# Value products of the first token tiles taken apart and set between the transposes

## The edit

The load of token tile 3 moves behind the two halves of the first value weights. The first pair's values are computed tile by tile (`first_values`), each tile in one or two stretches between transposes; for tile 0 the twelve products come in the order of their operands' readiness. GpSimd makes the low part of the first half of the value weights and of the first key weights, VectorE that of the second half. VectorE's statistics are taken singly and ahead of low parts, tile 6 is normalised by ScalarE and tile 7 by VectorE. The first keys' products are cut into chunks with the transposes of tiles 6 and 7 between. The fill ahead of tiles 2 and 3 (the last two entries of `AWAIT`) goes.

```diff
-AWAIT = 10, 2, 1, 6
+AWAIT = 10, 2
+
+
+FIRST_TERMS = ([(0, 0, 0), (0, 0, 1), (1, 0, 0), (1, 0, 1), (0, 0, 2), (0, 0, 3), (1, 0, 2), (1, 0, 3), (0, 1, 0), (0, 1, 1), (0, 1, 2),
+                (0, 1, 3)], [(a, b, c) for a, b in ((0, 0), (0, 1), (1, 0)) for c in range(C)])
 LAST = HEADS - 1
 
 
@@ -60,9 +64,9 @@
 EARLY = (("V", 0, 0), ("V", 0, 1), ("K", 0, 0), ("Q", 0, 0), ("K", 0, 1))
 
 
-VECTOR_NORMS, SCALAR_NORMS = (0, 1, 2, 3, 6), (4, 5, 7)
-
-VARIANCES = ((0, 1), (1, 1), (2, 1), (3, 1), (4, 2), (6, 2))
+VECTOR_NORMS, SCALAR_NORMS = (0, 1, 2, 3, 7), (4, 5, 6)
+
+VARIANCES = tuple((n, 1) for n in range(KT))
 
 
 ABS_ORDER = [MC + m for m in range(MC)] + [2 * MC + m for m in range(MC)] + list(range(MC))
@@ -513,11 +517,11 @@
             def load_first_v(half):
                 sp.dma_start(raw_v[:, v_half(half)], wv[0, :, v_half(half)]).then_inc(s_v0_in[half], 16)
 
-            for n in range(4):
+            for n in range(3):
                 load_x(n)
             for half in range(2):
                 load_first_v(half)
-            for n in range(4, 6):
+            for n in range(3, 6):
                 load_x(n)
             load_first_kq(0)
             for n in range(6, KT):
@@ -618,11 +622,25 @@
                 nc.gpsimd.tensor_tensor(w_v[:, pair % 2, 1, :], raw_v[:, :], f32(w_v[:, pair % 2, 0, :]), ALU.subtract
                                         ).then_inc(s_v, 1)
 
+            def first_v_lo():
+                pool.wait_ge(s_v0_hi, 1)
+                nc.gpsimd.tensor_tensor(w_v[:, 0, 1, v_half(0)], raw_v[:, v_half(0)], f32(w_v[:, 0, 0, v_half(0)]),
+                                        ALU.subtract).then_inc(s_v0[0], 1)
+
+            def first_k_lo():
+                pool.wait_ge(s_kq0_hi, 1)
+                nc.gpsimd.tensor_tensor(w_kqo[:, 0, 1, 0:D], raw_kqo[:, 0:D], f32(w_kqo[:, 0, 0, 0:D]), ALU.subtract
+                                        ).then_inc(s_k0, 1)
+
             for n, count in VARIANCES:
                 x_rstd_of(n, count)
                 for k in range(n, n + count):
                     if k in SCALAR_NORMS:
                         x_shift_of(k)
+                if n == 2:
+                    first_v_lo()
+                elif n == 4:
+                    first_k_lo()
             first_q_lo()
             kq_lo(1)
             v_lo(1)
@@ -712,20 +730,21 @@
                                      ).then_inc(s_kq0_hi, 1)
 
             x_hi(0)
+            first_v_hi(0)
             x_hi(1)
+            first_v_hi(1)
             x_hi(2)
-            first_v_hi(0)
-            first_v_hi(1)
+            first_kq_hi(0)
+            result_hi(("V", 0, 0))
             x_hi(3)
-            first_kq_hi(0)
             x_norm(4)
             x_norm(5)
-            result_hi(("V", 0, 0))
-            x_norm(7)
             x_hi(4)
+            x_norm(6)
             first_kq_hi(1)
-            for n in range(5, KT):
-                x_hi(n)
+            x_hi(5)
+            x_hi(6)
+            x_hi(7)
             kq_hi(1)
             result_hi(("V", 0, 1))
             result_hi(("K", 0, 0))
@@ -816,15 +835,10 @@
                 nc.vector.tensor_scalar(xin[:, n, :], xin[:, n, :], x_mv[:, 2 * n:2 * n + 1], x_rstd[:, n:n + 1], ALU.subtract,
                                         ALU.mult).then_inc(s_xn0, 1)
 
-            def first_v_lo(half):
-                dve.wait_ge(s_v0_hi, half + 1)
-                nc.vector.tensor_tensor(w_v[:, 0, 1, v_half(half)], raw_v[:, v_half(half)], f32(w_v[:, 0, 0, v_half(half)]),
-                                        ALU.subtract).then_inc(s_v0[half], 1)
-
-            def first_k_lo():
-                dve.wait_ge(s_kq0_hi, 1)
-                nc.vector.tensor_tensor(w_kqo[:, 0, 1, 0:D], raw_kqo[:, 0:D], f32(w_kqo[:, 0, 0, 0:D]), ALU.subtract
-                                        ).then_inc(s_k0, 1)
+            def first_v_lo():
+                dve.wait_ge(s_v0_hi, 2)
+                nc.vector.tensor_tensor(w_v[:, 0, 1, v_half(1)], raw_v[:, v_half(1)], f32(w_v[:, 0, 0, v_half(1)]),
+                                        ALU.subtract).then_inc(s_v0[1], 1)
 
             def x_lo(n):
                 dve.wait_ge(s_xhi, n + 1)
@@ -914,20 +928,22 @@
             early_norm(1)
             x_lo(0)
             early_norm(2)
+            x_lo(1)
+            first_v_lo()
             x_statistics(3, 1)
-            x_lo(1)
             x_lo(2)
+            x_statistics(4, 1)
             early_norm(3)
-            first_v_lo(0)
-            first_v_lo(1)
-            x_statistics(4, 2)
+            x_statistics(5, 1)
+            x_statistics(6, 1)
             x_lo(3)
-            x_statistics(6, 2)
-            early_norm(6)
+            x_statistics(7, 1)
+            x_lo(4)
+            early_norm(7)
+            x_lo(5)
             result_lo(("V", 0, 0))
-            first_k_lo()
-            for n in range(4, KT):
-                x_lo(n)
+            x_lo(6)
+            x_lo(7)
             result_lo(("V", 0, 1))
             result_lo(("K", 0, 0))
             result_lo(("Q", 0, 0))
@@ -1106,16 +1122,17 @@
 
                     pe.wait_ge(s_acc_free, done(RING[at - 2]))
 
-            def keys(op):
+            def keys(op, chunks=range(C)):
                 head, half = op[1], op[2]
-                if op in RING:
+                if op in RING and 0 in chunks:
                     take_turn(op)
-                for c in range(C):
+                for c in chunks:
                     for n, (a, b) in enumerate(TERMS):
                         ins = nc.tensor.matmul(bank(op)[:, :], w_kqo[:, head % 2, a, c * E:(c + 1) * E],
                                                xnt[:, b, c, half_of(half)], start=(c == 0 and n == 0),
                                                stop=(c == C - 1 and n == 2))
-                ins.then_inc(s_acc, 1)
+                if C - 1 in chunks:
+                    ins.then_inc(s_acc, 1)
 
             def queries(op):
                 head = op[1]
@@ -1145,18 +1162,28 @@
                     ins.then_inc(s_acc, 1)
                     return
                 for k in key_tiles:
-                    if pair == 0:
-
-                        pe.wait_ge(s_xlo, 2 * part + k + 1)
                     for c in range(C):
-                        if op == ("V", 0, 0) and k == 0 and c % (C // 2) == 0:
-
-                            pe.wait_ge(s_v0[c // (C // 2)], 1)
                         for n, (a, b) in enumerate(TERMS):
                             ins = nc.tensor.matmul(bank(op)[:, k * 2 * E:(k + 1) * 2 * E], xnt[:, a, c, q_tile(2 * part + k)],
                                                    w_v[:, pair % 2, b, c * 2 * E:(c + 1) * 2 * E],
                                                    start=(c == 0 and n == 0), stop=(c == C - 1 and n == 2))
                 if 1 in key_tiles:
+                    ins.then_inc(s_acc, 1)
+
+            def first_values(tile, first=0, last=3 * C):
+
+                part, k = tile // 2, tile % 2
+                op = ("V", 0, part)
+                for n, (a, b, c) in list(enumerate(FIRST_TERMS[tile > 0]))[first:last]:
+                    half = c // (C // 2)
+                    pe.wait_ge((s_xhi, s_xlo)[a], tile + 1)
+                    if tile == 0 and b:
+                        pe.wait_ge(s_v0[half], 1)
+                    elif tile == 0:
+                        pe.wait_ge(s_v0_hi, half + 1)
+                    ins = nc.tensor.matmul(bank(op)[:, k * 2 * E:(k + 1) * 2 * E], xnt[:, a, c, q_tile(tile)],
+                                           w_v[:, 0, b, c * 2 * E:(c + 1) * 2 * E], start=(n == 0), stop=(n == 3 * C - 1))
+                if k == 1 and last == 3 * C:
                     ins.then_inc(s_acc, 1)
 
             def scores(h, tile):
@@ -1299,15 +1326,26 @@
                     ins.then_inc(s_x1t, 1)
 
 
-            for n in range(4):
+            for n in range(2):
                 keep_busy(AWAIT[n])
                 x_transpose(n)
-            values(("V", 0, 0))
-            values(("V", 0, 1))
-            for n in range(4, KT):
-                x_transpose(n)
+            first_values(0, 0, C)
+            x_transpose(2)
+            first_values(0, C)
+            first_values(1)
+            first_values(2, 0, 2 * C)
+            x_transpose(3)
+            first_values(2, 2 * C)
+            first_values(3, 0, 2 * C)
+            x_transpose(4)
+            first_values(3, 2 * C)
+            x_transpose(5)
             pe.wait_ge(s_k0, 1)
-            keys(("K", 0, 0))
+            keys(("K", 0, 0), range(0, 1))
+            x_transpose(6)
+            keys(("K", 0, 0), range(1, 2))
+            x_transpose(7)
+            keys(("K", 0, 0), range(2, C))
             pe.wait_ge(s_kq, 1)
             pe.wait_ge(s_xlo, KT)
             queries(("Q", 0, 0))
```

## The computation

```python
def attention(x, W_Q, W_K, W_V, W_O):        # x 2 x 1024 x 512, 16 heads of 128, float32
    q = jnp.einsum('bsd,hed->bhse', x, W_Q)
    k = jnp.einsum('bsd,hed->bhse', x, W_K)
    v = jnp.einsum('bsd,hed->bhse', x, W_V)
    scores = jnp.einsum('bhse,bhme->bhsm', q, k) * scale
    scores = jnp.where(causal, -1e9, scores)
    z = jnp.einsum('bhsm,bhme->bhse', softmax(scores), v)
    return jnp.einsum('bhse,hde->bsd', z, W_O)
...
def ffn(x, w1, w3, w2):                       # hidden 1365, weights cut to -s, 0, s
    g = silu(x @ w1q.T) * (x @ w3q.T)
    return g @ w2q.T
...
x = x + layernorm(attention(layernorm(x), ...))
x = x + layernorm(ffn(layernorm(x), ...))
```

## Baseline

| what | value |
|---|---|
| time, median of 3 | 356.82 us |
| the profiled execution's own time | 357.32 us |
| its span, slowest core | 355.5 us (cores 354.4 to 355.5) |
| granted TensorE clock, by core | 0.995 to 0.999 |
| busy: TensorE | 343.9 us (97%) |
| busy: VectorE, ScalarE, GpSimd | 262.2, 159.0, 92.8 us |
| chain that ended last | TensorE 91%, VectorE 4%, DMA 2%, ScalarE 1% |

### One profiled run, no edit

One profiled execution on the slowest core, in us unless ns is written; L12 is line 12 of the kernel. 1 busy time (PEld: TensorE's weight loads), 2 busy tenths in 40 slices (PEclk: granted clock), 3 DMA queues, 4 the chain that ended last, 5 costly groups with the idle time before them and its releaser, 6 DMA issues.

```text
span 355.5 us, 5280 instructions; the slowest of 8 cores (354.4 to 355.5 us)
## 1 busy us (share of the span) xinstructions
PE 343.9 (97%) x1984; PEld 299.6 (84%) x1984; DVE 262.2 (74%) x562; ACT 159.0 (45%) x334; POOL 92.8 (26%) x80
## 2 busy tenths in 40 slices
PE   5899999999999999999999999999999999999993
PEld 5798889888888898889888898898888978978882
DVE  5964496989762677875879678767797578778993
ACT  2484572456362363663432636453626335333320
POOL 3362841244222042412240312242401201211001
PEclk9999999999999999999999999999999999999998
DMA  7987365121862020223130011320110300920001
GB/s 171 308 255 247 92 215 199 59 75 46 221 227 86 0 66 32 83 59 91 60 88 2 29 61 59 90 88 1 34 56 2 89 0 3 248 109 0 0 2 59
DMA packets 9097, 32.13 MB, mean 90 GB/s; under 512 B 1136, under 2 KB 1264, under 8 KB 8304
## 3 DMA queue, kind: packets, MB, share of 16 engines
q1 hardware_dynamic: 9072, 31.79, 29.5%
HBM read 31.26 MB, written 0.52 MB: 89 GB/s over the span
## 4 chain that ended last, share of the span: by engine, by line
PE 91%; DVE 4%; DMA 2%; ACT 1%; issue 1%; POOL 0%; SPq 0%; POOLq 0%; DVEq 0%
PE score L1115 12%; PE accum L1115 12%; PE accum L1141 9%; PE score L1178 9%; PE accum L1127 6%; PE tp L1244 4%; PE tp L1196 4%; PE score L1380 4%; PE accum L1156 3%; PE accum L1287 3%; PE tp L1287 3%; PE tp L1246 2%; PE accum L1217 2%; PE accum L1408 2%; PE score L1217 2%; DMA ternary_f<-x 2%
## 5 line engine op out<-in xcount | busy, mean ns | idle before, releaser
L608 POOL TENSOR_TENSOR w_kqo<-raw_kqo,w_kqo 128x512 fp32r<-128x512 f32 x16 | 20.7, 1296 | 144.7 <-ACT w_kqo L685 144.7
L745 ACT ACTIVATE probs<-score,small 128x512 f32<-128x512 f32 x48 | 32.8, 686 | 55.5 <-DVE small L944 39.4
L1115 PE MATMUL score<-tokens,w_kqo 128*128 128x512 f32 x192 | 47.6, 397 | 0.0
L1115 PE MATMUL accum<-tokens,w_kqo 128*128 128x512 f32 x192 | 46.3, 390 | 0.0
L1115 PEld LDWEIGHTS accum<-tokens,w_kqo 128*128 128x128 f32 x192 | 36.0, 188 | 7.5
L1115 PEld LDWEIGHTS score<-tokens,w_kqo 128*128 128x128 f32 x192 | 35.1, 188 | 6.9
L598 POOL TENSOR_TENSOR w_kqo<-raw_kqo,w_kqo 128x1024 fp32r<-128x1024 f32 x14 | 33.6, 2400 | 13.5 <-ACT w_kqo L681 13.5
L1178 PE MATMUL score<-keys,qt 128*128 128x512 f32 x144 | 36.5, 396 | 0.3 <-DVE qt L838 0.2
L1141 PE MATMUL accum<-w_v,tokens 128*128 128x512 f32 x144 | 33.5, 391 | 0.0
L1178 PEld LDWEIGHTS score<-keys,qt 128*128 128x128 f32 x144 | 26.2, 188 | 6.7 <-DVE qt L838 0.7
L1141 PEld LDWEIGHTS accum<-w_v,tokens 128*128 128x128 f32 x144 | 26.8, 188 | 5.5
(11 more groups left out here) (163 smaller groups left out, 748.7 us busy)
## 6 DMA issues: line engine op xcount, KB each, us to landing
raw_kqo<-wkqo SPq DMA_DIRECT2D x14, 512.0 KB, 3.7
ternary_f<-w SPq DMA_DIRECT2D x2, 2816.0 KB, 13.2
raw_kqo<-wkqo SPq DMA_DIRECT2D x18, 256.0 KB, 2.7
raw_v<-wv SPq DMA_DIRECT2D x7, 512.0 KB, 3.5
ternary_f<-x SPq DMA_DIRECT2D x8, 256.0 KB, 6.8
ternary_f<-w SPq DMA_DIRECT2D x1, 1536.0 KB, 10.2
tokens_f<-w SPq DMA_DIRECT2D x1, 1536.0 KB, 9.9
ternary_f<-w SPq DMA_DIRECT2D x1, 1280.0 KB, 8.7
```

Source lines behind the costliest of these rows:

```text
L608: nc.gpsimd.tensor_tensor(w_kqo[:, n % 2, 1, 2 * D:3 * D], raw_kqo[:, 2 * D:3 * D], f32(w_kqo[:, n % 2, 0, 2 * D:3 * D]), ALU.subtract).th ...
L745: nc.scalar.activation(probs[:, PLACES[n]:PLACES[n] + HALF], score[n][:, :], ACT.Exp, bias=negmax[:, t:t + 1], scale=1.0 if n == 1 else -1 ...
L1115: ins = nc.tensor.matmul(bank(op)[:, :], w_kqo[:, head % 2, a, c * E:(c + 1) * E], xnt[:, b, c, half_of(half)], start=(c == 0 and n == 0), ...
```

## A guess before measuring

The prediction took the head up to the first keys as the path, with tiles five to seven setting the pace; the last key product at 23.0 us against 24.1 gave 356.8 - 1.1 = 355.7 us, range 354.8 to 356.7 us.

## Timing with the edit

New time over old: 1.0024, so close to no change.

The changed kernel takes 357.96 us (median of 20 runs, 357.57 to 359.04) against 357.05 us for the kernel before on the same chip: ratio 1.0024, 95% interval 1.0016 to 1.0032. The forecast was 355.7 us.

What follows compares the result with a forecast made beforehand.

Steps and rivals of the forecast that it cites:

- Early products of token tile 0: Head, value products: tile 0's run at 9.8 to 12.2 us, tile 1's end at 13.6, tiles 2 and 3's about 17.7.
- the first term of the sum: End of the first values in the head: about 17.7 us against 19.6 before, of which about 0.8 us comes back later.
- GpSimd's row: Head, tiles 4 to 6: single statistics and rsqrts on GpSimd, which also carries two low parts; tiles five to seven set the pace.
- a wait of about 1 us for tile 5: Head, TensorE: it was expected to idle about 1 us until tile 5 is ready.
- forecast of 23.0 us for the end of the keys: Head, last key product: ends at about 23.0 us against 24.1 before, 1.1 us gained.
- The way to the slower side that the prediction named: Head: low key half (1.30 us) before tile 5's rsqrt, last transposes over 1 us later, queries wait; 357.2 us, slower 0.08.
- No wait between the keys and the queries: Head, keys to queries: no wait counted in the forecast; queries waiting for the last low part only in the slower case.
- What the head gains reaches the end nearly whole: Behind the first keys: work unchanged and TensorE filled, so the head's 1.1 us should reach the end nearly whole.

## Afterwards

### Why the prediction was wrong

The forecast was 355.7 us, 1.1 us less than before; the kernel took 357.96 us against 357.05, ratio 1.0024. The main cause of the outcome is what GpSimd was given to do ahead of a link of the chain: the low part of the first key weights (1.29 us) was put in front of tile 5's reciprocal deviation, which three more transposes and the queries hang on. With that one part made by VectorE again, in a stretch where it idled for 2.03 us, the kernel took 356.34 us against 356.83 for the kernel before, and the queries started at 22.25 us (mean of the eight cores) instead of 23.66. In the changed kernel, in the three runs with low parts back on VectorE and in the one with four waits added, the queries start 5.75 to 5.80 us behind the start of tile 5's norm, on every core; so what delays that norm delays them. A second cause, smaller than the 1.41 us that the key part makes at the queries, lies 220 us later: 0.39 us in head 12, which hang on the length of VectorE's program.

- **Early products of token tile 0: the start right, the rest too early.** I put their start at 9.8 us; it was 9.13 us on the slowest core and 8.75 us on the mean, 4.25 us sooner than before. But TensorE then idled for 1.12 us until tile 2 was normalised, and tile 0's products ended at 12.75 us instead of 12.2, tile 1's at 14.18 instead of 13.6, tile 3's at 18.39 instead of 17.7, all on the slowest core. So the first term of the sum, 1.9 us gained by the end of the values (19.6 - 17.7), was mis-sized: on the mean of the cores it was 0.76 us (18.99 before, 18.23 after, with two cores whose granted clock was 1.2 GHz for part of the way). It is not what decided: with four satisfied waits more on VectorE the values ended at 17.80 us on the mean, and the keys still at 23.24 instead of 23.27. The start is lead and not yet gain: TensorE runs through its products in one stretch later or in pieces earlier, and what counts is when the last tile has come through.
- **GpSimd's row: seen, but never added up.** This is the step that failed. The prediction had GpSimd carry two low parts among the deviations and expected a wait of about 1 us for tile 5; the wait was 0.95 us on the slowest core. But its forecast of 23.0 us for the end of the keys rests on no duration of the deviations of tiles 5 to 7. On GpSimd a tile costs 1.31 us (17.20 to 18.51 us from tile 5's first to tile 6's first instruction: 0.22, 0.57 and 0.26 us with gaps between), and the row ran from 14.42 to 20.71 us with no gap above 0.13 us. The end of the keys, put at 23.0 us, came at 23.84 us on the slowest core, and on the mean of the cores at 23.27 us against 23.49 before: of the 1.1 us gained there by the forecast 0.22 us were left. The key part's 1.29 us was the part of the row that could leave it: without it tile 5's norm started at 17.16 us instead of 18.47, and the keys ended at 21.86 us on the mean.
- **The way to the slower side that the prediction named was this one** (the key part ahead of tile 5's deviation, the last transposes more than 1 us later, the queries waiting for the last low part), priced at 357.2 us. It was held for the unlikely case (slower 0.08), without a sum of GpSimd's row that could have told the two apart. Even this price was low: by the measured ratio it would be 357.7 us (356.82 x 1.0024), and the 0.39 us in head 12 were not in it.
- **No wait between the keys and the queries: wrong.** The forecast put this wait at nothing, without a reason, and named it only on the way to the slower side. The queries need the low part of tile 7, which VectorE makes behind the low part of a value bank (0.68 us) that had stood ready since 14.82 us. TensorE waited 0.39 or 0.40 us on all eight cores. With that part made in VectorE's idle stretch the wait is 0.07 us and the queries start at 23.15 us, yet TensorE still waits 0.93 us for tile 5, and the kernel took 357.69 us against 356.77 for the kernel before: this is the smaller term (0.51 us at the queries, against 1.41 for the key part).
- **"What the head gains reaches the end nearly whole": right for what hangs on the schedule, wrong for one thing.** From the queries to head 12 it takes 220.65 us before and 220.73 after. But in head 12 VectorE stands idle for 0.50 us between two row maxima, where it was 0.14 us before, and the way from there to head 15 takes 51.91 us instead of 51.52. It hangs on how long VectorE's program is: moving two low parts to GpSimd made it 636 instructions long instead of 638. With two instructions of waiting added far ahead, 638 again, the way is 51.57 us; with one low part back, 637, 51.56 and 51.55; with another instruction moved but 636 in all, 51.89. That rules the changed schedule out. Why a place in the program costs some 0.35 us is argued and not shown: a block of VectorE's instructions that ends there fits, since two instructions shift it, and since an 8 KiB packet of the instruction queue shifts with it (it starts 2.02 to 2.35 us behind head 12's first scores with 637 or 638 instructions, 3.94 to 4.23 us with 636). The Trainium skill (Runtime: NRT & Kernel Launch, "Instruction fetch mechanics") says that each engine's instructions come in blocks over a queue of its own and that crossing into the next costs little, mostly hidden. By that rule, these 0.35 us are a crossing that fell where nothing hid it; the traces show the packet move, but not which engine fetched it or that VectorE waited for it.
- **One core's trace against another's.** The prediction took its start from the slowest core before, whose queries start at 23.94 us; the mean is 23.33 us. The cores of one run differ by 1.1 us in that moment, in the order in which the load of token tile 2 had landed (5.41 us on the core whose queries start at 22.86 us, 7.67 us on the one at 23.94), and a gain of 1.1 us cannot be read as the distance between a forecast and one of them. The trace before is also on the slow side: the last instruction at 354.91 us on the mean of its cores, against 354.61 us over 30 runs on the chip of the experiments.

The sum from the traces, changed kernel against the kernel before: 0.33 us lost at the queries, 0.39 us in head 12, 0.06 us between and behind them, 0.78 us in all; the times say 0.91 us (357.96 - 357.05). With the key part alone put back, the lead at the queries is 1.08 us by the traces (23.33 - 22.25), as much as the prediction had forecast for the whole change, but the likeness is luck: the times gained 0.49 us (356.34 against 356.83, ratio 0.9988, 0.9975 to 1.0002), and 0.30 us of the rest is the slow trace before. With all low parts back on VectorE the kernel took 356.30 us, ratio 0.9981 (0.9971 to 0.9991). So even the mended change is worth about half of the 1.1 us. Between the two runs that have the value halves on VectorE and the short way through head 12, the key part alone makes 1.60 us at the queries (23.87 and 22.27) and 1.10 us in time (357.40 and 356.30).

Not tried: the key part on GpSimd behind the last deviation, and the keys' products in one stretch again, where the change cuts them in three by transposes. In one stretch they took 2.99 us, in three 0.93, 0.94 and 1.63 us, 3.50 us, with some overlap between neighbours; the cut may cost some tenths.

### What to carry to other kernels

Before work is handed to an engine because the page shows it idle, write out its row of work in order with real durations and gaps: GpSimd was busy for a quarter of the span, but in these 6 us it was the engine that set the pace, and 1.29 us in front of a 1.3 us link cost 1.4 us. Give such work to the engine that idles at that moment, as VectorE did here. Starting the first product sooner is worth what the last one gains, and a difference of 0.3 to 0.4 us between two kernels can come from the length of an engine's program alone: compare landmarks over all cores before a reason is looked for in the schedule.

### What the runs showed of the hardware

- A normalisation on VectorE of 128x512 from SBUF to SBUF takes 0.52 to 0.55 us alone, and took 1.49 us when it began at 9.43 us, just behind the start of a 128x512 subtraction on GpSimd (9.36 to 10.63 us). It ended at 10.92 us, 0.29 us after GpSimd's. So it is on the six cores where GpSimd began first, by 0.06 or 0.07 us. On the other two the norm began first (at 8.45 against 8.57 us, and 8.17 against 8.69) and took 0.55 us; on the first of them GpSimd's subtraction then took 1.56 us. With the subtraction moved to VectorE the norm took 0.54 or 0.55 us on all eight cores. The Trainium skill (SBUF — State Buffer, "SBUF: two separate sides") has the two engines share one pair of ports under an exclusive lock that is held for a whole instruction, on VectorE's side for instructions with two SBUF inputs or in a mode that uses both ports; by that rule whichever begins second waits for the other's end. The trace agrees both ways that one of them is held, if the norm runs in such a mode, which no trace here tells. The 0.29 us between the two ends are less than a whole norm. GpSimd's key part did not hold all of VectorE: the low part of tile 3, from a PSUM bank, began 0.47 us into it and took its usual 0.66 us.
- The same subtraction takes 1.27 to 1.30 us on GpSimd and 0.66 to 0.68 us on VectorE.
- Two instructions more on VectorE at the start of the changed kernel cut an idle stretch 240 us later from 0.50 to 0.14 us, on all eight cores alike, and an 8 KiB packet of the instruction queue near it starts 2.0 us sooner behind head 12's first scores (2.05 us instead of 4.02, mean of the cores).
- On two of the eight cores the granted clock fell from 2.4 to 1.2 GHz in the head, from 10.8 to 14.2 us and from 10.6 to 14.0 us, behind an idle stretch of 1.12 or 1.11 us of TensorE. Four other cores of this trace idled there for 0.98 to 1.12 us and kept 2.4 GHz.
